# Row means folded into the weights, variances on ScalarE and a new engine order in the front of an eight-expert tower

## The diff under test

The rows of the projection and of the output weights (and bias) are centred once in the preparation, on VectorE (scale_projection, centre_outputs), so that the products come out with a mean of zero over the 256 features. The mean itself becomes one more column (CE + 1 = 265) of embed_project and mix_out; VectorE copies it out of PSUM in residual, one element a row. The variance of the embedding and of the mixed rows is then a sum of squares, taken by ScalarE with an accumulating Square (embed_square, mixed_square) instead of bn_stats and bn_aggr on VectorE; the retrieved rows keep theirs. GpSimd has fewer small steps for each block, and make_xhat needs no shift. The orders of stages on VectorE, ScalarE, TensorE and GpSimd are new; that of GpSimd and some small parts are left out below.

```diff
-        r1 = sb("r1", [P, 3, SUBS, CE])
+        r1 = sb("r1", [P, 3, SUBS, CE + 1])
...
             def embed_scales(m, pair):
                 a = slice(2 * pair, 2 * pair + 2)
-                g = slice(m * SUBS + 2 * pair, m * SUBS + 2 * pair + 2)
-                pl.wait_ge(S.h0_meanvar, SUBS * m + 2 * pair + 2)
+                pl.wait_ge(S.h0_var, SUBS * m + 2 * pair + 2)
                 base = [0]
-
-                def link(ins):
-                    _link(pl, S.h0_steps, 6 * m + 3 * pair, base, ins)
-                link(pl.tensor_tensor(sc_e[:, 0, a], mv_e[:, a, 1], eps[:, 0:2], ALU.add))
-                pl.tensor_tensor(sc_e[:, 2, a], mv_e[:, a, 0], minus1[:, 0:2], ALU.mult).then_inc(S.h0_steps, 1)
-                base[0] += 1
-                link(pw(sc_e[:, 1, a], sc_e[:, 0, a]))
-                pl.tensor_tensor(shift[:, g], sc_e[:, 2, a], sc_e[:, 1, a], ALU.mult).then_inc(S.h0_scales, 1)
+                _link(pl, S.h0_steps, 2 * m + pair, base,
+                      pl.tensor_tensor(sc_e[:, 0, a], var_e[:, a], eps[:, 0:2], ALU.add))
+                pw(sc_e[:, 1, a], sc_e[:, 0, a]).then_inc(S.h0_scales, 1)
 
             def embed_plus(m, pair):
 
                 a = slice(2 * pair, 2 * pair + 2)
-                pl.tensor_tensor(sc_e[:, 3, a], sc_e[:, 1, a], plus1[:, 0:2], ALU.add).then_inc(S.h0_plus, 1)
+                pl.wait_ge(S.h0_scales, 2 * m + pair + 1)
+                pl.tensor_tensor(sc_e[:, 2, a], sc_e[:, 1, a], plus1[:, 0:2], ALU.add).then_inc(S.h0_plus, 1)
...
+            def embed_square(m, s):
+
+                ac.wait_ge(S.h0_psum, SUBS * m + s + 1)
+                if s == 0:
+                    wait_after(ac, S.xT_psum, 2 * (m - 1))
+                ac.activation(xhat[:, m % 2, s, :], embed_bank(m, s)[:, NE:CE], ACT.Square, scale=1.0 / math.sqrt(D),
+                              accum_out=var_e[:, s:s + 1]).then_inc(S.h0_var, 1)
+
+            def mixed_square(m, s):
+
+                ac.wait_ge(S.h1_ready, SUBS * m + s + 1)
+                ac.activation(r1[:, m % 3, s, 0:D], hrow[:, m % 2, s, NE:CE], ACT.Square, scale=1.0 / math.sqrt(D),
+                              accum_out=var_h[:, m % 2, s:s + 1]).then_inc(S.h1_var, 1)
+
             def make_xhat(m, s):
                 ac.wait_ge(S.h0_scales, 2 * m + s // 2 + 1)
                 if s == 0:
                     wait_after(ac, S.xT_psum, 2 * (m - 1))
-                ac.activation(xhat[:, m % 2, s, :], embed_bank(m, s)[:, NE:CE], ACT.Identity,
-                              scale=sc_e[:, 1, s:s + 1], bias=shift[:, m * SUBS + s:m * SUBS + s + 1]
-                              ).then_inc(S.xhat_ready, 1)
+                ac.activation(xhat[:, m % 2, s, :], embed_bank(m, s)[:, NE:CE], ACT.Copy,
+                              scale=sc_e[:, 1, s:s + 1]).then_inc(S.xhat_ready, 1)
...
             for s in range(SUBS):
                 ev_eT(0, s)
+                if s:
+                    embed_square(0, s - 1)
+            embed_square(0, SUBS - 1)
             for s in range(SUBS):
                 make_xhat(0, s)
-            for u in range(NM + 3):
+            for u in range(NM + 4):
+                run(tanhs, u - 2, 3)
+                run(embed_square, later(u - 1), 2)
+                run(embed_square, later(u - 1), 3)
+                run(whole_turns, u - 2, 3)
                 run(ev_eT, later(u), 0)
-                run(tanhs, u - 2, 3)
-                run(whole_turns, u - 2, 3)
                 run(make_xhat, later(u - 1), 2)
                 run(make_xhat, later(u - 1), 3)
+                run(mixed_square, u - 4, 3)
                 run(ev_eT, later(u), 1)
                 run(sine, u - 2, 1)
                 run(round_xT, u - 1, 0)
                 run(round_xT, u - 1, 1)
+                run(embed_square, later(u), 0)
+                run(absolute, u - 2, 1)
+                run(embed_square, later(u), 1)
+                run(cosine, u - 2, 1)
                 run(ev_eT, later(u), 2)
-                run(absolute, u - 2, 1)
-                run(cosine, u - 2, 1)
                 run(tanhs, u - 1, 0)
-                run(ev_eT, later(u), 3)
+                run(make_xhat, later(u), 0)
                 run(whole_turns, u - 1, 0)
-                run(make_xhat, later(u), 0)
+                run(mixed_square, u - 3, 0)
                 run(tanhs, u - 1, 1)
                 run(make_xhat, later(u), 1)
                 run(whole_turns, u - 1, 1)
                 run(tanhs, u - 1, 2)
+                run(mixed_square, u - 3, 1)
                 run(whole_turns, u - 1, 2)
                 run(sine, u - 1, 0)
+                run(ev_eT, later(u), 3)
                 run(absolute, u - 1, 0)
                 run(cosine, u - 1, 0)
+                run(mixed_square, u - 3, 2)
...
+            def mean_of(out, rows):
+
+                ve.tensor_reduce(out, rows, AX.X, ALU.add).then_inc(S.rows_summed, 1)
+                summed[0] += 1
+                ve.wait_ge(S.rows_summed, summed[0])
+
             def scale_projection():
 
                 ve.wait_ge(S.proj_loaded, 16 * len(WCH))
                 for k, (a, n) in enumerate(WCH):
-                    ve.tensor_scalar(proj[0:n, k, NE:CE], proj[0:n, k, NE:CE], math.sqrt(D), None, ALU.mult
-                                     ).then_inc(S.table_ready, 1)
+                    mean_of(rsum[0:n, k:k + 1], proj[0:n, k, NE:CE])
+                    ve.tensor_scalar(proj[0:n, k, CE:CE + 1], rsum[0:n, k:k + 1], 1.0 / math.sqrt(D), None, ALU.mult
+                                     ).then_inc(S.rows_summed, 1)
+                    summed[0] += 1
+                    ve.wait_ge(S.rows_summed, summed[0])
+                    ve.tensor_scalar(proj[0:n, k, NE:CE], proj[0:n, k, NE:CE], math.sqrt(D), proj[0:n, k, CE:CE + 1],
+                                     ALU.mult, ALU.subtract).then_inc(S.table_ready, 1)
+
+            def centre_rows(n, rows, mean):
+
+                mean_of(rsum[:, n:n + 1], rows)
+                ve.tensor_scalar(mean, rsum[:, n:n + 1], 1.0 / D, None, ALU.mult).then_inc(S.rows_summed, 1)
+                summed[0] += 1
+                ve.wait_ge(S.rows_summed, summed[0])
+                ve.tensor_scalar(rows, rows, mean, None, ALU.subtract).then_inc(S.rows_summed, 1)
+                summed[0] += 1
+                ve.wait_ge(S.rows_summed, summed[0])
+
+            def centre_outputs():
+
+                ve.wait_ge(S.woT_loaded, 32)
+                for k in range(KC):
+                    centre_rows(len(WCH) + k, woT[:, k, NE:CE], woT[:, k, CE:CE + 1])
+                centre_rows(len(WCH) + KC, bo_bc[:, 0:D], bo_bc[:, D:D + 1])
...
+                ve.tensor_copy(r1[:, :, :, CE], crow[:, CE:CE + 1].unsqueeze(2).broadcast_to([P, 3, SUBS])
+                               ).then_inc(S.mixed, 1)
...
-            def embed_stats(m, pair):
-                ve.wait_ge(S.h0_psum, SUBS * m + 2 * pair + 2)
-                stats(m, pair, S.h0_stats, S.h0_meanvar, lambda s: embed_bank(m, s)[:, NE:CE], st_e, mv_e)
-
             def residual(m, s):
 
                 ve.wait_ge(S.h0_plus, 2 * m + s // 2 + 1)
                 ve.wait_ge(S.xhat_ready, SUBS * m + s + 1)
-                wait_after(ve, S.h1_ready, SUBS * (m - 3) + s + 1)
-                ve.scalar_tensor_tensor(r1[:, m % 3, s, :], embed_bank(m, s)[:, 0:CE], sc_e[:, 3, s:s + 1],
-                                        crow[:, :], ALU.mult, ALU.add).then_inc(S.r1_ready, 1)
+                wait_after(ve, S.h1_var, SUBS * (m - 3) + s + 1)
+                ve.tensor_copy(shift[:, m * SUBS + s:m * SUBS + s + 1], embed_bank(m, s)[:, CE:CE + 1])
+                ve.scalar_tensor_tensor(r1[:, m % 3, s, 0:CE], embed_bank(m, s)[:, 0:CE], sc_e[:, 2, s:s + 1],
+                                        crow[:, 0:CE], ALU.mult, ALU.add).then_inc(S.r1_ready, 1)
...
-                ve.scalar_tensor_tensor(hrow[:, m % 2, s, 0:CE], mix_bank(m, s)[:, 0:CE], sc_r[:, m % 2, 1, s:s + 1],
+                ve.scalar_tensor_tensor(hrow[:, m % 2, s, 0:CE + 1], mix_bank(m, s)[:, 0:CE + 1], sc_r[:, m % 2, 1, s:s + 1],
                                         r1[:, m % 3, s, :], ALU.mult, ALU.add).then_inc(S.h1_ready, 1)
-
-            def mixed_stats(m, pair):
-                ve.wait_ge(S.h1_ready, SUBS * m + 2 * pair + 2)
-                stats(m, pair, S.h1_stats, S.h1_meanvar, lambda s: hrow[:, m % 2, s, NE:CE], st_h, mv_h[:, m % 2])
 
             gain_centroids()
             centre_centroids()
             scale_projection()
             score_columns()
             keep_bias()
+            centre_outputs()
             out_columns()
-            embed_stats(0, 0)
             fold_mix()
             residual(0, 0)
             residual(0, 1)
-            embed_stats(0, 1)
             fold_keys()
             residual(0, 2)
             residual(0, 3)
-            for u in range(NM + 4):
-                run(residual, later(u - 1), 1)
-                run(fraction, u - 2, 1)
```

(158 more changed lines are left out.)

8 lines of the change are left out of this document (3 added, 5 removed).

## What the kernel has to compute

```python
h = embed(x)                                   # gathered row (340 wide) @ proj, times sqrt(256)
h = h + attn(layernorm(h))                     # the front ends here
h = h + ffn(layernorm(h))                      # 8 experts, 1024 tokens each

def attn(x):
    key, value, query = x @ Wk.T + bk, x @ Wv.T + bv, x @ Wq.T + bq
    kp = tanh(key @ Wkp.T + bkp) * phase_scale
    qp = tanh(query @ Wqp.T + bqp) * phase_scale
    mem_r = cumsum over chunks of 64 of value * cos(kp)
    mem_i = cumsum over chunks of 64 of value * sin(kp)
    ret = (mem_r * cos(qp) + mem_i * sin(qp)) / sqrt(256)
    return x + layernorm(ret, g, b) @ Wo.T + bo

def ffn(x):                                    # scores = layernorm(x) @ centroids.T
    rows = balanced_assignment(scores)         # each expert takes its best 1024 of the tokens left
    return x + gelu(layernorm(x)[rows] @ w1 + b1) @ w2 + b2
```

## The kernel as it stood

| | before |
|---|---|
| time, median of 3 runs | 953.61 us (951.81 to 953.61) |
| the profiled execution's own time | 958.93 us |
| its span | 957.2 us |
| PE busy | 848.2 us (89%) |
| DVE busy | 768.0 us (80%) |
| ACT busy | 578.3 us (60%) |
| POOL busy | 379.3 us (40%) |
| PE share of the chain that ended last | 48% |

### One profiled run, no edit

One profiled execution on the slowest core, in us unless ns is written; L12 is line 12 of the kernel. 1 busy time (PEld: TensorE's weight loads), 2 busy tenths in 40 slices (PEclk: granted clock), 3 DMA queues, 4 the chain that ended last, 5 costly groups with the idle time before them and its releaser, 6 DMA issues.

```text
span 957.2 us, 14768 instructions
## 1 busy us (share of the span) xinstructions
PE 848.2 (89%) x4656; PEld 661.3 (69%) x4656; DVE 768.0 (80%) x1846; ACT 578.3 (60%) x985; POOL 379.3 (40%) x572
## 2 busy tenths in 40 slices
PE   6989999999999999863039999999999999999996
PEld 6656565555555555432038889888889988889996
DVE  2478888888888888898878889898988989888432
ACT  2566666666666666643028485675857667585772
POOL 5344655665555555354030330423324033331431
PEclk9999999999999999996559899999989989998999
DMA  7211121111111111001040130414104041230110
GB/s 210 85 30 29 53 52 52 50 44 47 46 47 35 53 52 44 23 23 67 0 138 1 53 125 2 149 34 131 53 23 150 12 144 40 79 105 12 57 40 34
DMA packets 33807, 58.10 MB, mean 61 GB/s; under 512 B 5614, under 2 KB 25538, under 8 KB 33730
## 3 DMA queue, kind: packets, MB, share of 16 engines
q0 software_dynamic: 9216, 28.06, 10.3%
q1 hardware_dynamic: 23554, 28.47, 9.1%
q10 hardware_dynamic: 960, 0.63, 0.2%
HBM read 40.23 MB, written 16.91 MB: 60 GB/s over the span
## 4 chain that ended last, share of the span: by engine, by line
PE 48%; DVE 4%; issue 1%; DMA 1%; ACT 1%; POOL 0%; POOLq 0%; DVEq 0%; ACTq 0%
PE bank L1465 20%; PE bank L1482 19%; PE bank L1442 5%; PE bank L1332 2%; PE bank L1480 1%; DVE above L1038 1%; DVE cnt L1042 1%; DMA hrow<-h_rows,lists 1%; PE bank L1427 0%; DVE cand L1034 0%; POOL out_rows L502 0%; DVE st_h L897 0%; DVE hrow L970 0%; DVE steps L887 0%; DVE flag L1059 0%
## 5 line engine op out<-in xcount | busy, mean ns | idle before, releaser
L1356 PE MATMUL bank<-xT,wkqv 128*128 128x512 f32 x384 | 179.0, 598 | 2.1 <-ACT xT L560 2.1
L495 POOL DMA_INDIRECT hrow<-h_rows,lists x64 | 67.7, 1058 | 253.9 <-DVE lists L1135 234.3
L1482 PE MATMUL bank<-w2hi,hhi 128*128 128x256 f32 x512 | 148.5, 290 | 0.0
L1482 PE MATMUL bank<-w2lo,hhi 128*128 128x256 f32 x512 | 144.5, 282 | 0.0
L1482 PE MATMUL bank<-w2hi,hlo 128*128 128x256 f32 x512 | 144.5, 282 | 0.0
L710 ACT ACTIVATE hf<-bank,b1s 128x512 f32<-128x512 f32 x128 | 87.6, 684 | 86.1 <-PE bank L1465 49.7
L1326 PE MATMUL bank<-proj,eT 128*128 128x264 f32 (+1 forms) x384 | 100.6, 399 | 24.5 <-DVE r L912 24.3
L502 POOL DMA_INDIRECT out_rows<-xhat,lists x64 | 64.7, 1010 | 121.2 <-DVE xhat L1174 104.5
L1166 DVE TENSOR_TENSOR hlo<-hf,hhi 128x512 fp32r<-128x512 f32 x128 | 87.3, 686 | 29.2 <-ACT hhi L717 28.5
L1356 PEld LDWEIGHTS bank<-xT,wkqv 128*128 128x128 f32 x384 | 68.8, 192 | 60.3 <-issue 56.6
L1326 PEld LDWEIGHTS bank<-proj,eT 128*128 128x128 f32 (+1 forms) x384 | 69.9, 195 | 42.4 <-issue 33.3
(11 more groups left out here) (195 smaller groups left out, 1820.4 us busy)
## 6 DMA issues: line engine op xcount, KB each, us to landing
h_rows<-hrow SPq DMA_DIRECT2D x16, 520.0 KB, 3.1
w1s<-in_w SPq DMA_DIRECT2D x8, 1024.0 KB, 5.6
w2s<-in_w SPq DMA_DIRECT2D x8, 1024.0 KB, 9.6
erow<-in_table,row_of POOLq DMA_INDIRECT x64, 3.7
b2s<-in_b SPq DMA_DIRECT2D x8, 128.0 KB, 3.5
hrow<-h_rows,lists POOLq DMA_INDIRECT x64, 2.8
out_rows<-xhat,lists POOLq DMA_INDIRECT x64, 2.4
work<-in_proj ACTq DMA_DIRECT2D x1, 340.0 KB, 4.7
```

The costliest lines, as they stand in the source:

```text
L495: pl.indirect_dma_start(grow[:, kb, s, :], None, h1_rows, which).then_inc(g_rows[kb][s], 16)
L1356: x = mm(bank[:, :], wkqv[:, w, k, c * P:(c + 1) * P], xT[:, k, :], start=(k == 0), stop=(k == KC - 1))
L1482: x = mm(banks[2 + s][:, 0:D], h[:, f, a], w[:, f, :], start=False, stop=(f == FC - 1 and n == 2))
```

## Forecast, written ahead of the run

The prediction took TensorE, at 23 us a block, as the limit left in the front. From 953.61 us, a gain of 24 us over 16 blocks, less 3 us for start and end, gave 932 us, range 921 to 948 us.

## Timing with the edit

New time over old: 0.9655, so faster.

| | before | after |
|---|---|---|
| time, median | 953.61 us | 920.26 us (919.9 to 921.63, 4 runs) |
| ratio to before | | 0.9655 (95% interval 0.9639 to 0.9672) |
| span of the profiled execution | 957.2 us | 918.2 us |
| its own time | 958.93 us | 919.9 us |
| ACT busy | 578.3 us (60%) | 610.0 us (66%) |

The kernel became 33.4 us faster by the medians. The two traces differ by 39.0 us, since the traced execution of the kernel before was 5.3 us above its median and that of the kernel after was not, so shares are read from the traces and the total from the medians.

The account below looks back on a forecast made before the run.

Parts of the forecast that it names:

- TensorE waited for a residual on VectorE: Front blocks: TensorE's main wait, 22.2 us in 12 blocks, for the residual that frees the embedding's banks.
- the statistics' time on VectorE: Front: both statistics leave VectorE, 47.3 us in 12 blocks, 3.9 us a block; mean copies give back about 0.6 us.
- TensorE as the limit left over: Front, after the change: ScalarE and VectorE stay below TensorE's 23 us a block, so TensorE alone limits.
- the size of the gain: Front: most of TensorE's wait goes, about 1.5 us a block, 24 us over 16 blocks.
- the floor: Front: a block of about 25 us can fall towards TensorE's 23 us.
- its wait of 1.85 us: Front: TensorE's wait per block for the residual on VectorE; most of it, not all, was expected to go.
- The 3 us taken off for the start and the end: Before the first block and at the pipeline's end: centring the weights and the end reduce the gain by 3 us.
- Eight squares a block: Front, ScalarE: eight added squares at 558 ns cost 4.5 us, taking its 16 us a block to about 20.5.
- VectorE was put at about 19 us: Front: VectorE's work in a block falls to about 19 us once both statistics leave it.
- The rival, squares that come late in ScalarE's queue: Front: late squares free the banks later, a block grows 0.5 us, about 962 us; chance of slower 0.12.

## Afterwards

### Why the prediction was right in direction and too small

**The main cause.** The change took away nearly every wait of TensorE in the front, so that its stream runs almost without a gap: busy 91 to 93 of 100 us before, 99.7 to 100 after, both at a granted clock of 1.00, and a block of 512 tokens fell from about 25.1 to 22.6 us. It needed both halves of the change. With the squares on ScalarE and the old orders of stages the kernel took 0.9947 of the time of before; with the new orders and the statistics put back on VectorE, at the one set of places that was tried, 1.0337; with both, 0.9655.

**What the time was lost to before.** The prediction said that TensorE waited for a residual on VectorE, which waited for scales made by GpSimd from VectorE's statistics. That was right, and more lay behind it. The first limit was GpSimd's queue: the embedding's variances were ready at 203.2 us and taken up at 209.26 us, behind the row scalars of another block, one of which took 3.77 us. That step took 3.77 us in some blocks of the trace and 1.67 us in others; the next one followed 25.2 to 25.7 us behind the long ones and 24.4 to 24.7 us behind the short ones. Putting the embedding's scales ahead of the row scalars in the kernel before, with nothing else changed, gave 0.9832. The second limit is VectorE's own time. With that swap a block took 23.7 us and VectorE was busy for 92% of it, from which it is argued for the kernel before. For the changed kernel a run shows it: idle statistics added to VectorE, read by nobody, brought the ratio from 0.9655 back to 0.9831. The prediction named the statistics' time on VectorE as what would be won. With the old orders, moving them won 0.5%, and with the swap of GpSimd's steps as well 1.5% (0.9847), no more than the swap alone.

**TensorE as the limit left over: borne out, and the size of the gain wrong.** TensorE was not the limit before: with a half of the value product left out, some 1.7 us of TensorE's stream in a block, the kernel before took 1.0001 of its time. After the change TensorE is the one engine almost without idle time. The step that failed is the size of the gain. The prediction took TensorE's 23 us of busy time in a 25 us block for the floor, and let about 1.5 us of its wait of 1.85 us go, 24 us in 16 blocks. In the traces the 16 blocks took 37.8 us less. The traces differ by 5.7 us more than the medians; if that lies in the blocks, which no run shows, about 32 us are left, 2.0 us a block (estimate). Nearly all of the wait went (2.6 us in 275 us are left), and the floor was too high: TensorE's busy time in a block fell as well, from 23.1 to about 22.5 us. In two kernels with about 1 us of wait in a block, that with the swap on GpSimd and that with idle statistics on VectorE, it was 22.7 and 22.8 us. So the busy time recorded for this stream held more than its work when it stopped and started; what the surplus is, these runs do not show.

**The 3 us taken off for the start and the end: too much.** Centring the weights takes VectorE time before the first block, and the first pass of the key, query and value product starts 1.0 us later (36.2 against 35.2 us). At the end nothing was lost: the last score follows the last of these passes 1.6 us sooner, and 0.6 us is gained behind it, so that start and end together win 1.2 us where 3 us were to be lost. With the blocks, put too small by about 8 us, that is the way from the 932 us predicted to 920.26 us, 0.7 us below the range of 921 to 948 us.

**The terms of ScalarE and VectorE.** Eight squares a block were put at 4.5 us, by the row of a normalising pass, and ScalarE at about 20.5 us. Its busy time rose from 16.1 to 18.3 us only: a square with the read of its accumulator holds ScalarE for 0.36 to 0.40 us, and the normalising pass became shorter (558 to 471 ns). The forecast lost nothing by this, since ScalarE is busy for 81 of 100 us and does not set the block. VectorE was put at about 19 us and came to 18.8 us.

**The rival, squares that come late in ScalarE's queue: real, in the old order.** The prediction's way to the other side was that ScalarE delivers its squares late and a block grows by 0.5 us. In the changed kernel this did not happen: TensorE waits for no normalised row there. With the old orders, the squares on ScalarE and the embedding's scales first on GpSimd, the kernel took 0.9847. ScalarE stood for 1.80 us on another tile before it made the squares, and TensorE waited 0.93 us in a block for the rows normalised with them. The rest of the way to 0.9655, 1.9%, came with the rest of the new orders together; which part of them, these runs do not tell apart.

**How near the next limit is.** With TensorE's stream cut by the same half of the value product, the changed kernel became slower, 0.9756. In its trace GpSimd's row scalars had moved onto VectorE's scans, and the group took 7.0 us where it takes 5.5 us in the changed kernel; the embedding's scales came 5.6 us after the squares and not 3.3 us, and TensorE waited about 1.8 us a block. That this chain made it slower is read from the trace and was not tested alone. The order of the changed kernel is tight, and good for its own durations.

### What to carry to other kernels

When the busiest engine waits, follow the wait through the queues of the engines that look idle: here GpSimd, 55 to 61% busy, held the front, because it took its steps in the wrong order, and one swap was worth half of a large change. The statistics moved to ScalarE brought 0.5% until they stood at the right place in the orders of the engines, so price a move and its order as one step. A floor worked out from the busy time of an engine that stops and starts can be too high: here it was 23 us a block, and the stream without gaps took 22.6 us. And do not add up the rows of neighbouring instructions on one engine without looking at their starts: here the rows of the squares and their reads add up to 4.7 us a block, and ScalarE's busy time rose by 2.2 us.

### What the runs showed of the hardware

GpSimd's small steps are held up while VectorE scans. In the changed kernel with less TensorE work a step of 128 x 4 elements that takes 0.20 us alone took 2.11 us when it began 0.15 us behind the start of a scan of 2.3 us, and ended with it. The power step behind it took 3.57 us when it began under the second scan; in the changed kernel, where it begins 0.45 us ahead of the scans, it took 1.66 us. Here it mattered which of the two began first. The Trainium skill, page "SBUF — State Buffer", section "Who interferes with whom", says that a VectorE instruction with two inputs in SBUF contends with a GpSimd instruction that reads SBUF, and that the port pair they share is an exclusive lock; the trace agrees for the scan, which reads two SBUF tiles, with the 2.11 and 3.57 us above.

An indirect DMA issued by GpSimd is held up in the same way. In the old order with the squares on ScalarE and the swap, the ten issues from 100 to 375 us that began under a scan took 2.97 to 2.98 us each, and those that began clear of the scans and of VectorE's products of two 128 x 1024 tiles 0.95 to 1.07 us:

```profile
204.72 0.95 POOL L364 DMA_INDIRECT erow<-in_table,row_of  x1 [0.30 <-issue]
...
217.54 2.98 POOL L364 DMA_INDIRECT erow<-in_table,row_of  x1 [0.18 <-issue]
```

An accumulating Square on ScalarE leaves a second instruction behind it, the read of the accumulator, whose row is 194 to 204 ns long. The read begins before the row of the square ends, and the next square begins 0.36 us after the first; behind an activation of the same 128 x 256 elements without a sum the next instruction begins after 0.26 us (203.24 to 203.50 us in the changed kernel). So the sum over 256 elements costs about 0.10 us here (estimate from these starts).
